# Gate activation of the experts in two halves, and a gate tile that waits for its two PSUM banks separately

### What is the reference?

```python
def _fused_linear(x, W, qa, qb, scale, w):
    out = x @ W.T
    a = jnp.einsum('th,krh->tkr', x, qa)
    b = jnp.einsum('tkr,khr->tkh', a, qb)
    mix = jnp.einsum('tkh,tk->th', b, w)
    return out + scale[None, :] * mix
...
def expert(muW, gW, gqa, gqb, gs, uW, uqa, uqb, us, dW, dqa, dqb, ds, w):
    xe = x + w @ muW.T
    gate = jax.nn.silu(_fused_linear(xe, gW, gqa, gqb, gs, w))
    up = _fused_linear(xe, uW, uqa, uqb, us, w)
    return _fused_linear(gate * up, dW, dqa, dqb, ds, w)
outs = jax.vmap(expert, in_axes=(0,) * 13 + (1,))(mask_up_W, gate_W, ..., soft)
y = jnp.einsum('fth,tf->th', outs, scalar).reshape(b, s, h)
sh = jax.nn.silu(hidden_states @ sh_gate_W.T) * (hidden_states @ sh_up_W.T) @ sh_down_W.T
return y + sh
```

### What does the change do?

For the experts' gate tiles the count of finished parts goes up by two for a tile, once for each half of 512 tokens, and so does the count of parts read out. ScalarE applies Silu to 512 columns when the first half is finished, and to the other 512 when the second is. A gate or up tile of an expert that gets the set of an expert's gate tile waits for the first half to be free before its first matmul, and for the second half before its second matmul. All other users of a set wait for both halves, as before, and the number and order of the matmuls stay as they were.

```diff
--- before.py
+++ after.py
@@ -155,12 +155,16 @@
         self.ready_n = [0] * 4
         self.free_n = [0] * 4
         self.of = {}
-
-    def take(self, key, readers=1):
+        self.last = [None] * 4
+        self.prev = {}
+
+    def take(self, key, readers=1, parts=1):
         s = self.n % 4
         self.n += 1
         before = self.free_n[s]
-        self.ready_n[s] += 1
+        self.prev[key] = self.last[s]
+        self.last[s] = key
+        self.ready_n[s] += parts
         self.free_n[s] += readers
         self.of[key] = (s, self.ready_n[s], before, before + readers)
 
@@ -228,7 +232,7 @@
         for f in (2 * p, 2 * p + 1):
             s.take(("qa", f))
             for m in range(KB_I):
-                s.take(("g", f, m))
+                s.take(("g", f, m), 2, 2)
                 s.take(("u", f, m))
                 if f == 2 * p:
                     for k in mask_slots(p).get(m, ()):
@@ -428,6 +432,10 @@
                     landed[key] = (ringf_in[nf % 6], 16 * (nf // 6 + 1))
                     nf += 1
 
+        def wait_half(e, key):
+
+            e.wait_ge(free[S.of[key][0]], S.of[key][2] - 1)
+
         def wait_piece(e, key):
             s, n = landed[key]
             e.wait_ge(s, n)
@@ -614,7 +622,8 @@
                 load_down(p)
 
         def eng_tensor(e):
-            def tile(key, wkey, kb, rhs, start=0, stop=None, halves=(0, HALF), end=True, per_k=None):
+            def tile(key, wkey, kb, rhs, start=0, stop=None, halves=(0, HALF), end=True, per_k=None,
+                     second=False):
 
                 s = S.of[key][0]
                 buf, o, _ = where[wkey]
@@ -623,6 +632,8 @@
                     if per_k is not None:
                         per_k(k)
                     for n0 in halves:
+                        if second and k == 0 and n0:
+                            wait_set(e, key)
                         mm = e.matmul(PS[s][:, n0:n0 + HALF], buf[:, o + k * 128:o + k * 128 + 128],
                                       rhs(k)[:, n0:n0 + HALF], start=(k == 0),
                                       stop=(k == kb - 1 and end))
@@ -894,9 +905,16 @@
                     for m in range(KB_I):
                         for w in ("g", "u"):
                             key = (w, f, m)
-                            wait_set(e, key)
-                            wait_piece(e, key)
-                            tile(key, key, KB_D, xe, end=False)
+                            before = S.prev[key]
+                            if before[0] == "g" and before[1] != "s":
+
+                                wait_half(e, key)
+                                wait_piece(e, key)
+                                tile(key, key, KB_D, xe, end=False, second=True)
+                            else:
+                                wait_set(e, key)
+                                wait_piece(e, key)
+                                tile(key, key, KB_D, xe, end=False)
                         if m == 0:
                             e.wait_ge(aw_ready, 3 * p + h + 1)
                             e.wait_ge(qb_ready, f + 1)
@@ -907,7 +925,7 @@
                                 mm = e.matmul(PS[s][:, n0:n0 + HALF],
                                               QB[f % 2][r:r + 64, m * 128:m * 128 + 128],
                                               AW[r:r + 64, n0:n0 + HALF], start=False, stop=True)
-                                if n0:
+                                if n0 or w == "g":
                                     mm.then_inc(ready[s], 1)
                         if h == 0:
                             for k in mask_slots(p).get(m, ()):
@@ -1027,8 +1045,11 @@
             for f in range(NF):
                 for m in range(KB_I):
                     key = ("g", f, m)
-                    wait_ready(e, key)
-                    e.activation(gu_(f, m), ps(key)[:, 0:T], AF.Silu).then_inc(free[S.of[key][0]], 1)
+                    s, n = S.of[key][0:2]
+                    e.wait_ge(ready[s], n - 1)
+                    e.activation(gu_(f, m)[:, 0:HALF], PS[s][:, 0:HALF], AF.Silu).then_inc(free[s], 1)
+                    e.wait_ge(ready[s], n)
+                    e.activation(gu_(f, m)[:, HALF:T], PS[s][:, HALF:T], AF.Silu).then_inc(free[s], 1)
             for t in range(NT):
                 rows_rstd(1, t)
                 e.wait_ge(nmr, NT + t + 1)
```

### What did one profiled run look like?

How to read it: one execution, slowest core, us unless ns; L and a number is a source line. 1 busy time by engine, 2 the same in 40 slices (tenths; PEclk the granted TensorE clock), 3 DMA queues, 4 the chain that set the end, 5 groups by cost and what they waited for, 6 DMA issues and landing times.

```text
span 3839.6 us, 41867 instructions; the slowest of 8 cores (3834.2 to 3839.6 us)
## 1 busy us (share of the span) xinstructions
PE 3755.3 (98%) x17421; PEld 1682.4 (44%) x17770; DVE 1008.8 (26%) x1184; ACT 670.4 (17%) x643; POOL 305.7 (8%) x574
## 2 busy tenths in 40 slices
PE   7999999999999999999999999999999999999998
PEld 3444444444444444444444444444444444444444
DVE  2633345333222421122211222212212112121114
ACT  1345543555310421000000000000000000000001
POOL 1100000000000000100000100001000010000000
PEclk9999999999999999999999999999999999999999
DMA  7654444444654544446344654437463456534444
GB/s 115 96 99 76 76 74 81 78 77 76 141 115 82 108 74 81 79 71 124 66 77 81 133 96 98 75 68 143 69 126 68 78 103 106 121 67 77 79 84 128
DMA packets 94416, 351.72 MB, mean 92 GB/s; under 512 B 10510, under 2 KB 15886, under 8 KB 88342
## 3 DMA queue, kind: packets, MB, share of 16 engines
q0 software_dynamic: 84064, 291.93, 44.7%
q1 hardware_dynamic: 10166, 57.07, 4.7%
HBM read 628.13 MB, written 12.73 MB: 167 GB/s over the span
## 4 chain that ended last, share of the span: by engine, by line
PE 93%; DMA 2%; ACT 1%; issue 1%; DVE 1%; POOL 0%; another core or an unknown queue 0%; DVEq 0%; ACTq 0%; POOLq 0%; SPq 0%
PE PS L626 67%; PE PS L864 18%; PE PS L689 3%; PE PS L907 1%; DMA XA<-xt 1%; PE PS L848 1%; ACT GU L1031 1%; DMA RINGA<-wstream 1%; PE PS L832 1%; PE PS L646 1%; PE PS L801 1%; DVE ACC L1112 0%; PE PS L715 0%; PE PS L818 0%; ACT XN L1004 0%
## 5 line engine op out<-in xcount | busy, mean ns | idle before, releaser
L626 PE MATMUL PS<-XA,RINGF 128*128 128x512 bf16 x4137 | 916.3, 379 | 11.1 <-ACT GU L1031 6.4
L626 PE MATMUL PS<-U,RINGA 128*128 128x512 bf16 x3136 | 690.4, 380 | 7.2 <-DMA RINGA<-wstream 3.9
L626 PE MATMUL PS<-XB,RINGF 128*128 128x512 bf16 x2886 | 639.2, 379 | 9.8 <-ACT GU L1031 6.4
L626 PEld LDWEIGHTS PS<-XA,RINGF 128*128 128x128 bf16 x4224 | 408.8, 98 | 510.4 <-issue 24.9
L626 PEld LDWEIGHTS PS<-U,RINGA 128*128 128x128 bf16 x3200 | 313.7, 98 | 383.6 <-issue 7.8
L626 PEld LDWEIGHTS PS<-XB,RINGF 128*128 128x128 bf16 x2944 | 284.8, 98 | 362.3 <-issue 24.9
L514 POOL DMA_DIRECT2D RINGF<-wstream x352 | 187.5, 536 | 2319.0 <-PE PS L907 1207.0
L864 PE MATMUL PS<-RINGF,GU 128*128 128x512 bf16 x1638 | 363.9, 379 | 8.0 <-DVE XB L1241 3.5
L626 PE MATMUL PS<-XA,RINGA 128*128 128x512 bf16 x1631 | 357.9, 379 | 1.7
L1112 DVE TENSOR_TENSOR ACC<-ACC,PS 128x1024 f32<-128x1024 f32 (+1 forms) x104 | 117.9, 1133 | 683.6 <-PE PS L832 477.1
L1031 ACT ACTIVATE GU<-PS 128x1024 bf16<-128x1024 f32 x44 | 45.1, 1024 | 1357.3 <-PE PS L907 1357.3
(11 more groups left out here) (149 smaller groups left out, 1992.3 us busy)
## 6 DMA issues: line engine op xcount, KB each, us to landing
RINGF<-wstream POOLq DMA_DIRECT2D x304, 512.0 KB, 6.4
RINGA<-wstream POOLq DMA_DIRECT2D x95, 640.0 KB, 6.8
RINGA<-wstream POOLq DMA_DIRECT2D x52, 512.0 KB, 5.8
XB<-x1t SPq DMA_DIRECT2D x16, 1024.0 KB, 15.6
RINGF<-wstream POOLq DMA_DIRECT2D x40, 384.0 KB, 4.6
XA<-x1t SPq DMA_DIRECT2D x12, 1024.0 KB, 15.9
ACC<-xn SPq DMA_DIRECT2D x8, 1024.0 KB, 31.4
out<-ACC SPq DMA_DIRECT2D x8, 1024.0 KB, 3.9
```

The lines of the kernel that those rows point to most:

```text
L626: mm = e.matmul(PS[s][:, n0:n0 + HALF], buf[:, o + k * 128:o + k * 128 + 128], rhs(k)[:, n0:n0 + HALF], start=(k == 0), stop=(k == kb - 1 ...
```

### How fast was the old version?

| | |
|---|---|
| time, median of 3 runs | 3847.09 us (3844.73 to 4228.02) |
| profiled execution | 3841.09 us, span of the slowest core 3839.6 us |
| spans of the 8 cores | 3834.2 to 3839.6 us, granted TensorE clock 0.997 to 0.999 |
| TensorE matmuls busy | 3755.3 us (98%) |
| VectorE / ScalarE / GpSimd busy | 26% / 17% / 8% |
| Silu of the experts' gates (L1031) | 88 instructions of 1024 ns |
| chain that ended last | TensorE 93%, of it L626 (the tiles) 67%; L1031 1% |

### What did the forecast say?

TensorE was taken to bound the kernel, its matmuls busy for 98% of the span. The sum was 3847 - 9.6 (shorter stops) + 1.6 (extra met waits) = 3839 us, with a range of 3830 to 3847.

### What happened to the run time?

New time over old: 0.996, so close to no change.

The changed kernel takes 3831.25 us (median), against 3847.31 us for the kernel before in the same comparison: 16.06 us less. The ratio is 0.996, with a 95% interval of 0.9945 to 0.9976, so between 9 and 21 us less. The profiled execution took 3831.41 us, its spans by core 3819.6 to 3829.9 us, the granted TensorE clock 0.997 to 0.999, as before.

The account below looks back on a forecast made before the run.

Parts of the forecast that it names:

- The place and the size of what was to be had: Behind blocks ending in two mask tiles: 32 TensorE stops, listed at 12.9 us, true loss 0.56 us each, 18 us.
- the first matmul would go on time: Next gate tile after a stop: its first matmul goes at its due time, 1823.37, where before it started at 1823.93.
- the second would be the one to wait: Same gate tile: second matmul, due at 1823.58, needs Silu's second half and goes near 1823.85, against 1824.15 before.
- VectorE, busy for 26% of the span before and after, had slack: VectorE, which takes the gate after Silu: gets it no later and has slack; no time was put on it.
- how much of a stop comes back: At the 32 stops: 0.30 us each, 9.6 us in all; about half the loss stays as a wait inside the tile.
- Silu was to start at 0.43 us: At a stop: first half finished one pair of low-rank matmuls, 0.27 us, sooner, so Silu starts near 1822.39.
- The two halves were to run one behind the other: Silu on ScalarE: each half about 0.60 us, ending near 1822.99 and 1823.60; together 0.2 us longer than one whole.
- From the end of Silu to the matmul 0.25 us were allowed: At the second bank: Silu's second half ends near 1823.60, the second matmul goes near 1823.85.
- a price for waits that are met: Extra waits already met when reached, 44 by the set table: take 1 to 2 us back, 1.6 in the sum.
- a break in the overlap of matmuls at each of 76 waits: Between a tile's first two matmuls: 0.2 us each, 15 us lost against 9.6 gained, 3853 us; no chance of its own.

### Why the time came out near the fast end of the range

**The main cause.** The forecast was 8 us less (3839 us); the kernel took 3831 us, 16 us less. The gain comes from 32 stops of TensorE in the first experts of the four pairs, behind each block that ends in two mask tiles: the next gate tile needs the PSUM set that Silu is still reading. A stop cost 0.56 us and costs 0.08 us with the change. Blocks went from 15.88 to 15.40 us, and 0.48 us x 32 = 15.4 us is the measured gain within its interval (16.06 us in the medians; the ratio is 0.996). Two of the 32 stops gave back only 0.20 us on the profiled core, since Silu started 0.28 us late there, for a cause that stays open; with them the sum is 14.8 us. Two thirds belong to the bank-wise wait: with Silu in halves but a wait for the whole set, blocks took 15.72 us and the kernel 4.6 us less than before, an amount within its noise. Of these 0.32 us a stop, about 0.10 is by estimate a shorter release, which the order of two waits gives as well (below), and 0.22 that the second bank is needed one matmul later. The early start of the first half is needed too: without it blocks took 15.62 us and the gain was 6.5 us.

**Right.** The place and the size of what was to be had: 32 stops of 0.56 us, 18 us, although the list of waits showed 12.9. That list counts idle time from the modelled end of the last matmul, 0.38 us after its start, while the next could have started after 0.22; the difference, 0.16 us a stop, is lost time that the list leaves out. The view misleads in the changed kernel as well: it lists no wait for Silu, and yet 0.08 us a stop were there, which went away when the second bank was needed one matmul later (blocks of 15.32 us). Right too was that the first matmul would go on time and that the second would be the one to wait, and that VectorE, busy for 26% of the span before and after, had slack.

**Mis-sized: how much of a stop comes back.** The forecast was 0.30 us a stop, 9.6 us in all, with half of the loss kept as a wait for the second bank. It was 0.48 us. The range of 3830 to 3847 us held the time by 1 us; the mechanism was right, and the gain came out at double its forecast. Three terms of the stop were off, counted from the first low-rank matmul:

- Silu was to start at 0.43 us and started at 0.48: 0.05 us lost. The first half was taken to be finished 0.27 us before the second, half of the time of the four low-rank matmuls; with Silu made to wait for both halves it started 0.22 us later.
- The two halves were to run one behind the other, the second 0.60 us after the first. It starts 0.50 us after it, although the first is listed with 0.60: neighbours on ScalarE overlap by 0.10 us in the trace. With a half listed at 0.59 us and not 0.61, the second half ended at 1.56 us and not at 1.64. The Trainium skill, page "ScalarE: Activation LUTs", section "What ACT_TABLE_LOAD costs", says that back-to-back ACTIVATEs overlap by about 93 ns; the trace agrees. Two halves therefore hold a set hardly longer than one whole Silu: 1.08 us from the first start to the last end, against 1.03.
- From the end of Silu to the matmul 0.25 us were allowed, as the profile before shows it. It took 0.15 us at the second bank. In the kernel before, the set's wait is followed by the wait for the weights; inside the tile it stands alone. With the order of those two waits exchanged in the kernel before, the release took 0.14 us instead of 0.24, and the blocks went from 15.88 to 15.77 us.

The sum is -0.05 + 0.13 + 0.10 = 0.18 us, what was missing between 0.30 and 0.48; the middle term is the 0.08 us of the earlier end and the 0.05 us of the late start that it made up.

**Wrong: a price for waits that are met.** 1.6 us were put aside for the 44 tiles in which the new wait holds nobody up. In the second experts, which have 40 of these tiles, a block takes 14.46 us in both kernels, so they cost nothing that the trace shows. For the same reason the way in which it might have become slower, a break in the overlap of matmuls at each of 76 waits, did not occur.

The Trainium skill, page "Perfetto Trace Analysis", section "Optimizing Scalar/DVE Operations", says that breaking up instructions may let work be completed sooner where ScalarE or VectorE isn't saturated but causes bubbles on other engines. The runs agree: Silu split alone was worth 0.16 us a stop, and 0.48 where TensorE also took the halves one by one.

### What carries over to other kernels?

Where TensorE waits for a reader of PSUM, let the reader start on the first finished bank, free it by itself, and let the next tile wait for each bank only ahead of the matmul that writes it; if the second bank's release still stops the tile, put that bank's first matmul later (here one place was enough). Size such a stop by the spacing of the blocks against the same block without it, not by the list of waits, which leaves out the time that the pipelined end of the last matmul covers. Where one matmul needs several waits, put last the one that ends last.

### What did the runs show of the hardware?

- Two Silu instructions of 128x512 from PSUM, listed with 597 and 591 ns, start 0.50 us apart, also when both of their inputs are finished before the first starts: the second starts before the first's end in the trace.
- TensorE's release from a wait for ScalarE takes 0.24 us to the matmul where a second, long met wait follows it, and 0.14 us where it comes last or alone. The runs show the difference of 0.10 us, not what makes it.
- A wait between two matmuls of one tile that is already met leaves their spacing as it was: 14.46 us a block of the second experts with it and without it, and with the second bank needed one matmul later 15.32 us a block of the first experts, which is 14.46 and the four mask matmuls.
